# PSUM split as six single banks and one pair in two stages, and a low-rank turn in quarters

## What was changed

PSUM becomes one tensor of eight banks. In stages A and D the ring has six single banks, and every projection uses the same pair (banks 6 and 7); in B, C and E it stays at four banks and two pairs. In E the turn is issued in four quarters after j = 24, 26, 28, 30 instead of two halves after 23 and 26, the fourth `v2` after 27 instead of 28, and `rank` waits for the turn's tiles one by one. The rows of E's first tile are loaded into the four `xe` buffers, earlier; their statistics (`st`) and normalisation (`zn`) are spread over the last three recurrence tiles. In those tiles some of the last layer norm's steps (`post_d`, `fin_block`) come one or two steps later, and in E's first tile ScalarE's three `fin_block` are spread over j = 1, 5, 9.

```diff
-E_TURN, E_LAG, E_V2 = (23, 26), 4, (6, 12, 18, 28)
+E_TURN, E_LAG, E_V2 = (24, 26, 28, 30), 4, (6, 12, 18, 27)
...
+        holder = [None] * 8
+        ring, pairs, turns = [0], [4, 6], [0]
+
+        def take(key, first, size):
+            self.at[key] = first
+            self.prev[key] = []
+            for i in range(first, first + size):
+                if holder[i] is not None and holder[i] not in self.prev[key]:
+                    self.prev[key].append(holder[i])
+                holder[i] = key
+
+        def layout(single, pair):
+            ring[:], pairs[:] = range(single), pair
+            turns[0] = 0
...
+            take(key, ring[turns[0] % len(ring)], 1)
+            turns[0] += 1
...
+            take(key, pairs[pair], 2)
...
+        layout(6, (6, 6))
         turn(0)
...
+        layout(4, (4, 6))
         for g in range(GB, GC):
...
+        layout(6, (6, 6))
         for g in range(GD, GE):
...
+        layout(4, (4, 6))
         for g in range(GE, GEND):
...
     def free(self, e, key):
-        n = self.P.n[key] - 4
-        if n >= 0:
-            e.wait_ge(self.ra if self.P.by[n] == "act" else self.rv, self.P.count[n])
+        for old in self.P.prev[key]:
+            self.emptied(e, old)
...
     def rank(self, g):
-        k.emptied(e, ("t", g, 3))
         for r in range(2):
             key = ("p", g, r)
             k.free(e, key)
             for c in range(8):
+                if r == 0 and c % 2 == 0:
+                    k.emptied(e, ("t", g, c // 2))
...
         for g in range(GD + 1, GE):
                 if g > GD + 1:
                     if i == 0:
-                        self.post_d(g - 1, 2)
                         self.y_d(g - 1, 3)
                     if i == 1:
                         self.stp_d(g - 1, 3)
                     if i == 2:
+                        self.post_d(g - 1, 2)
+                    if i == 4:
                         self.post_d(g - 1, 3)
...
-            if n == GE:
-                self.st(n, 0)
-                self.st(n, 1)
+                if g + 1 == GE and i >= 6:
+                    self.zn(GE, i - 4)
+            if GE - g in (2, 3):
+                self.st(GE, 6 - 2 * (GE - g))
+                self.st(GE, 7 - 2 * (GE - g))
             if g + 1 < GE:
                 self.difference(g + 1)
                 self.mix(g + 1, "k", 0)
             else:
                 self.ev_turn(GE)
-            if n == GE:
-                self.zn(n, 0)
-                self.zn(n, 1)
             self.ro(g, 0)
...
-            if n == GE:
-                self.st(n, 3)
-                self.zn(n, 3)
+            if g + 2 == GE:
+                self.zn(GE, 0)
+                self.zn(GE, 1)
```

More of the change, by code:

```diff
@@ L59, in __init__ @@
     def __init__(self):
-        self.n, self.by, self.count = {}, [], []
-        self.m, self.pair, self.prev, self.full = {}, [], [], []
+        self.n, self.m, self.at, self.out, self.full, self.prev = {}, {}, {}, {}, {}, {}
         had = {"act": 0, "dve": 0}
-        last = {0: None, 1: None}
+        holder = [None] * 8
[10 more added lines that the diff above has]
+            turns[0] = 0
         def bank(key, by):
-            self.n[key] = len(self.by)
+            self.n[key] = len(self.n)
             had[by] += 1
-            self.by.append(by)
-            self.count.append(had[by])
+            self.out[key] = (by, had[by])
+            take(key, ring[turns[0] % len(ring)], 1)
+            turns[0] += 1
         def duo(key, pair):
[L72 to L76, removed]
+            self.m[key] = len(self.m)
+            self.full[key] = sum(key[0] == "down" for key in self.m)
+            take(key, pairs[pair], 2)
         def turn(g, part=0, of=1):
@@ L133, in __init__ @@
                 if j in E_TURN and g + 1 < GEND:
-                    turn(g + 1, E_TURN.index(j), 2)
+                    turn(g + 1, E_TURN.index(j), 4)
             if g + 1 < GEND:
@@ L289, in memory @@
         assert max(end_a, S + 28672) <= 212856, (end_a, S)
-        self.p1 = [nc.alloc_psum_tensor(f"p1_{i}", [128, TT], F32) for i in range(4)]
-        self.p2 = [nc.alloc_psum_tensor(f"p2_{i}", [128, D], F32) for i in range(2)]
+        self.p = nc.alloc_psum_tensor("p", [128, 8, TT], F32)
         c = self.cols
@@ L336, in bank, with duo @@
     def bank(self, key):
-        return self.p1[self.P.n[key] % 4]
+        return self.p[:, self.P.at[key], :]
+    def duo(self, key):
+        at = self.P.at[key]
+        return self.p[:, at:at + 2, :].rearrange("p b f -> p (b f)")
     def free(self, e, key):
-        n = self.P.n[key] - 4
-        if n >= 0:
-            e.wait_ge(self.ra if self.P.by[n] == "act" else self.rv, self.P.count[n])
+        for old in self.P.prev[key]:
+            self.emptied(e, old)
     def full(self, e, key):
@@ L347, in emptied @@
     def emptied(self, e, key):
[L348 to L357, removed]
+        if key in self.P.m:
+            e.wait_ge(self.r2, self.P.m[key] + 1)
+        else:
+            by, count = self.P.out[key]
+            e.wait_ge(self.ra if by == "act" else self.rv, count)
     def duo_full(self, e, key):
-        e.wait_ge(self.pd, self.P.full[self.P.m[key]])
+        e.wait_ge(self.pd, self.P.full[key])
     def z_done(self, e, g, b):
@@ L407, in x_loaded @@
             e.wait_ge(self.xaL[q % 16], 16 * (q // 16 + 1))
-        elif g > GE:
-            e.wait_ge(self.xeL[b], 16 * (g - GE))
+        elif g >= GE:
+            e.wait_ge(self.xeL[b], 16 * (g - GE + 1))
         else:
@@ L418, in x_of @@
     def x_of(self, g, b):
-        return self.xa[(4 * g + b) % 16] if g <= GB else self.xe[b] if g > GE else self.xin[b % 2]
+        return self.xa[(4 * g + b) % 16] if g <= GB else self.xe[b] if g >= GE else self.xin[b % 2]
     def fin_no(self, g, b):
@@ L449, in load_x @@
         k, e = self.k, self.e
-        if g > GE + 1:
+        if g > GE:
             k.z_done(e, g - 1, b)
-        elif g > GE:
-            k.z_done(e, GE, 3)
+        elif g == GE:
+            k.z_done(e, GD - 1, 3)
         elif b >= 2:
@@ L456, in load_x @@
         elif g > GB + 1:
-            k.z_done(e, GD - 1 if g == GE else g - 1, b + 2)
+            k.z_done(e, g - 1, b + 2)
         else:
@@ L462, in load_x @@
         k.stored(e, before, b)
-        if g > GE:
+        if g >= GE:
             e.dma_start(out=k.xe[b][:, :], in_=k.src(g, b)).then_inc(k.xeL[b], 16)
@@ L564, in run @@
         for g in range(GD + 1, GE):
+            if g + 3 == GE:
+                for b in range(4):
+                    self.load_x(GE, b)
             if g + 2 < GE:
@@ L567, in run @@
                     self.load_z(g + 2, b)
[L568 to L571, removed]
+            elif g + 1 == GE:
                 e.wait_ge(k.mr, 2 * (g - GD))
@@ L671, in run_a @@
                     e.wait_ge(k.eg, 2 * (g + 1))
-                k.duo_free(e, key)
+                k.free(e, key)
                 ps = k.duo(key)
@@ L804, in u2 @@
         if j == 0:
-            k.duo_free(e, ("q", g))
+            k.free(e, ("q", g))
         k.emptied(e, ("v1", g, j))
@@ L841, in run_e @@
                 if j in E_TURN and g + 1 < GEND:
-                    self.turn(g + 1, E_TURN.index(j), 2)
+                    self.turn(g + 1, E_TURN.index(j), 4)
                 if g > GE and j in E_V2:
@@ L1224, in state @@
         n = 8 * (g - GD) + i
-        e.wait_ge(k.rv, k.P.count[k.P.n[key]])
+        k.emptied(e, key)
         e.tensor_tensor_scan(k.ssq[i % 2][:, :], k.dec[:, i:i + 1].broadcast_to([128, TT]), k.kv[i % 2][:, :],
@@ L1276, in run_d @@
         for g in range(GD + 1, GE):
-            n = g + 2
             if g > GD + 1:
@@ L1322, in run_d @@
             self.stp_d(g, 1)
-            if n == GE:
-                self.st(n, 2)
-                self.zn(n, 2)
             self.ro(g, 2)
@@ L1611, in run_d @@
                         self.fin_block(g - 1, 1)
-                    if i == 2:
+                    if i == 3:
                         self.fin_block(g - 1, 2)
-                    if i == 5:
+                    if i == 6:
                         self.fin_block(g - 1, 3)
@@ L1640, in run_e @@
                              scale=1.0).then_inc(k.ra, 1)
-                if j == 3 and g == GE:
-                    for b in (1, 2, 3):
-                        self.fin_block(g - 1, b)
+                if j in (1, 5, 9) and g == GE:
+                    self.fin_block(g - 1, j // 4 + 1)
                 if j == 3 and g > GE + 1:
@@ L1820, in run_d @@
                 self.rq(g - 1, 3)
-            if g + 2 == GE:
-                self.rs(GE, 0)
-                self.rs(GE, 1)
+            if GE - g in (2, 3):
+                self.rs(GE, 6 - 2 * (GE - g))
+                self.rs(GE, 7 - 2 * (GE - g))
             if g + 1 == GE:
@@ L1835, in run_d @@
             self.rq(g, 1)
-            if g + 2 == GE:
-                self.rs(GE, 2)
             self.rq(g, 2)
-            if g + 2 == GE:
-                self.rs(GE, 3)
```

## The program it belongs to

```python
# 1 gate stage (A), then its MLP (B): eigenstate mixer with a gate
h    = concat(coupled complex decay scan of (xn @ w_in.T)) @ w_out.T
x1   = xn_in + sigmoid(xn @ w_gate.T + b_gate) * h
out1 = x1 + silu(layernorm(x1) @ w_mlp1.T + b) @ w_mlp2.T + b
# 2 gated MLP with int weights (C)
out2 = (silu(z @ wg.T) * (z @ wu.T)) @ wd.T
# 3 recurrence (D): token shift, then S_t = decay * S_{t-1} + k_t * v_t
k, v, r = xk @ Wk.T, xv @ Wv.T, sigmoid(xr @ Wr.T)
out3 = z + r * (S @ Wo.T)
# 4 low-rank MLP (E)
out4 = gelu(z @ U1 @ V1 + b1) @ U2 @ V2 + b2
```

## Baseline

| what | value |
|---|---|
| profiled execution, its own time | 3299.98 us |
| span of its slowest core | 3298.2 us |
| busy: TensorE, VectorE, ScalarE, GpSimd | 96%, 47%, 34%, 13% |
| VectorE busy in 2600 to 2700 us (recurrence) | 75.76 us of 100 |
| recurrence tile, first L772 to the next | 2621.18 to 2681.17 us; the last but one 2861.62 to 2930.04 us |
| gate-stage tile, start of one turn to the next | 182.67 to 210.81 us |
| in that tile: fourth projection (L678) starts; third multiply (L1063) runs | 209.94 us; 209.11 to 210.33 us |

### Its profile

How to read it: one execution, slowest core, us unless ns; L and a number is a source line. 1 busy time by engine, 2 the same in 40 slices (tenths; PEclk the granted TensorE clock), 3 DMA queues, 4 the chain that set the end, 5 groups by cost and what they waited for, 6 DMA issues and landing times.

```text
span 3298.2 us, 44913 instructions; the slowest of 8 cores (3291.9 to 3298.2 us)
## 1 busy us (share of the span) xinstructions
PE 3177.5 (96%) x15600; PEld 1470.5 (45%) x15600; DVE 1562.9 (47%) x2735; ACT 1109.7 (34%) x1606; POOL 431.9 (13%) x451
## 2 busy tenths in 40 slices
PE   5999999999999999999999999999999999989997
PEld 2444444444444444444444444444444444434443
DVE  7773322322232222343343333333257788786786
ACT  3554122212311221121121121211255666636665
POOL 3554111101111121000000000000000000011111
PEclk9999999999999999999999999999999999999998
DMA  6778412211221147621112112011722222264443
GB/s 170 193 196 169 126 59 82 103 58 64 83 102 58 52 128 156 131 86 58 36 71 74 36 71 74 36 64 68 138 81 74 90 88 88 93 153 141 158 156 128
DMA packets 89793, 329.29 MB, mean 100 GB/s; under 512 B 9955, under 2 KB 10339, under 8 KB 86502
## 3 DMA queue, kind: packets, MB, share of 16 engines
q1 hardware_dynamic: 55878, 193.63, 17.7%
q0 software_dynamic: 8640, 51.91, 9.9%
q10 hardware_dynamic: 25056, 80.89, 6.1%
HBM read 278.68 MB, written 99.61 MB: 115 GB/s over the span
## 4 chain that ended last, share of the span: by engine, by line
PE 78%; DVE 11%; issue 5%; ACT 3%; DMA 1%; POOL 1%; DVEq 0%; ACTq 0%; POOLq 0%; SPq 0%
PE p L722 22%; PE p L706 15%; PE p L693 15%; PE p L734 11%; PE p L663 3%; PE p L835 2%; PE p L808 2%; DVE ssq L1226 2%; PE p L610 2%; PE p L772 1%; DVE kv L1218 1%; DVE q L937 1%; DVE rbuf L1246 1%; PE p L820 1%; DVE q L938 1%
## 5 line engine op out<-in xcount | busy, mean ns | idle before, releaser
L722 PE MATMUL p<-xnT,cw 128*128 128x512 bf16 x3456 | 749.0, 380 | 3.0 <-DVE hc L1128 3.0
L722 PEld LDWEIGHTS p<-xnT,cw 128*128 128x128 bf16 x3456 | 338.4, 98 | 412.1 <-issue 5.5
L693 PE MATMUL p<-xnT,w_sb 128*128 128x512 bf16 x2304 | 498.7, 379 | 0.0
L706 PE MATMUL p<-w_sb,h 128*128 128x512 bf16 x2304 | 498.7, 379 | 0.0
L1457 ACT ACTIVATE res<-res,qnm 128x1024 f32<-128x1024 f32 x136 | 155.7, 1145 | 727.4 <-DVE res L953 726.4
L734 PE MATMUL p<-wd_sb,hc 128*128 128x512 bf16 x1728 | 374.4, 379 | 0.0
L1128 DVE SCALAR_TENSOR_TENSOR hc<-p,sg 128x512 bf16<-128x512 f32 x216 | 149.3, 692 | 473.3 <-PE p L722 473.3
L693 PEld LDWEIGHTS p<-xnT,w_sb 128*128 128x128 bf16 x2304 | 225.4, 98 | 271.8
L706 PEld LDWEIGHTS p<-w_sb,h 128*128 128x128 bf16 x2304 | 225.1, 98 | 269.7
L1540 ACT ACTIVATE sg<-p 128x512 f32<-128x512 f32 x216 | 129.0, 597 | 597.6 <-PE p L722 591.9
L1526 ACT ACTIVATE h<-p,cols_sb 128x512 bf16<-128x512 f32 x288 | 197.8, 687 | 326.4 <-PE p L693 322.3
(11 more groups left out here) (183 smaller groups left out, 3208.2 us busy)
## 6 DMA issues: line engine op xcount, KB each, us to landing
s_t<-res ACTq DMA_DIRECT2D x104, 512.0 KB, 2.6
res<-s_t SPq DMA_DIRECT2D x100, 512.0 KB, 4.2
xin<-s_t SPq DMA_DIRECT2D x54, 512.0 KB, 4.5
res<-xs SPq DMA_DIRECT2D x40, 512.0 KB, 6.7
x1r<-x_t SPq DMA_DIRECT2D x36, 512.0 KB, 7.4
w_sb<-w POOLq DMA_DIRECT2D x32, 512.0 KB, 11.8
xin<-x_t SPq DMA_DIRECT2D x32, 512.0 KB, 6.9
out<-res ACTq DMA_DIRECT2D x32, 512.0 KB, 2.8
```

What stands on the lines that cost most here:

```text
L693: ins = e.matmul(k.bank(key)[:, :], k.w1[:, i, c, :], x[:, c, :], start=(c == 0), stop=(c == 7))
L706: ins = e.matmul(ps[:, TT * h:TT * h + TT], hh, k.w2[:, c, TT * h:TT * h + TT], start=(c == 0), stop=(c == 31))
L722: ins = e.matmul(k.bank(key)[:, :], k.cw[:, s, c, :], x[:, c, :], start=(c == 0), stop=(c == 7))
```

## Forecast, written ahead of the run

TensorE, busy 96% of the span, was taken to bound the kernel. Recurrence +20 us, gate stage about -10, low-rank stage about 0 with -4 for its first tile: +6 us, so 3306 us, 8 in 10 between 3289 and 3322.

## On the chip

Change in run time: +0.66%.

The changed kernel takes 1.0066 times the time before, interval 1.0042 to 1.009: 3320.51 and 3322.61 us against a median of 3299.89 us. Ratios and times here leave out runs in which one or both dies of the chip were slowed down, and in the one trace that has such a die a core of the other die is shown.

What follows compares the result with a forecast made beforehand.

Steps and rivals of the forecast that it cites:

- The main cause: Recurrence: the second projection waits for VectorE to empty the single pair, about 5.3 to 5.7 us in each of seven tiles.
- The size of it: Recurrence: about +4 us in six tiles, some 4 us gained in the seventh; +20 us in all.
- old waits: Recurrence: TensorE's waits, about 2.5 us a tile, go away; gate stage: 13.2 us of waits for ScalarE go.
- The matmuls behind the wait: Recurrence: a stop of that length may cost clock, 1.6 us more a tile.
- The spread statistics: Recurrence, seventh tile, 68.4 us before: spreading the next stage's statistics gains some 4 us.
- The gate stage: 13.2 us of waits go, but the fourth projection waits for a multiply and moves up less: about -10 us.
- The low-rank stage: Quarters about 0, with -4 us for the first tile's start.
- the quarters: Low-rank turn: TensorE's waits go, but VectorE empties the first quarter late and the last copies come later: about 0.

## Review

### Why the prediction named the right wait and set its cost too low

**The main cause, forecast and found.** The forecast was that with one pair of banks for every projection the second projection of a recurrence tile must wait 5.3 to 5.7 us for VectorE's multiply of the first, which stands behind the next tile's difference and a mix. It waited 5.58 us in five of seven tiles, 42.7 us in all seven. This is the cause of the slower kernel: with the recurrence alone back on two pairs and four single banks, and all else of the change kept, the stage fell from 554.1 to 521.1 us and the kernel to 0.9951 (0.9928 to 0.9975) of the time before, while the whole change took 1.0066 (1.0042 to 1.009). With one pair and four single banks there the stage still took 550.8 us, so the missing pair is what costs. With one pair kept and only that multiply moved ahead of the difference and the mix, the stage took 543.6 us.

The Trainium skill, "Trainium Kernel Development and Optimization", Best Practices, says that regular gaps can mean that buffer space has run out. This trace agrees: the gap comes in seven of the eight tiles, and goes when the second pair is back.

**The size of it: +20 us forecast for the recurrence, +32.0 measured on the slowest core** (549.9 to 554.1 us on the eight cores, against 522.0 to 522.4). The forecast added six tiles at +4 us, a seventh at -4 and nothing else. Measured were +33.0 us in the first six tiles, -3.3 in the seventh, +2.5 ahead of the first tile's gate matmuls and -0.2 at the end.

- A slip in the sum. A wait of 5.3 to 5.7 us, less 2.5 us of old waits, is 2.8 to 3.2 us, and not the 2.5 that the forecast went on with.
- The matmuls behind the wait. The forecast took 1.6 us a tile from a row of eight matmuls behind a 7.09 us wait. Behind the new waits 16 matmuls took 5.7 to 6.2 us instead of 3.62, so 2.1 to 2.6 us a tile; in the tile shown the granted clock stood at 0.50 for 4.4 us. Behind the 7.09 us wait it had been at 0.51 for 3.4 us only, so the row of one wait did not give the size of the others. With these two terms mis-sized, the first five tiles grew by 4.5 to 5.8 us each, where 4 was forecast.
- The spread statistics. The forecast let them gain 4 us in the seventh tile and put nothing on the tiles that receive them. The seventh gained 3.3, but the sixth grew by 7.7, about 2.7 more than its neighbours, because the statistics put ahead of the difference there waited 5.49 us for a load (on four of the eight cores under 4 us, which left TensorE's wait at 5.6 to 5.9 us; this is read from the trace, no run was made on it).
- The start of the stage, left out of the sum, grew by 2.5 us. With six single banks TensorE comes to the next tile's operands earlier, and a single wait of 4.9 us for a mix took the place of several short ones (with four single banks and one pair that wait was 1.8 us). VectorE's last step of that mix began 34.9 us behind the start of the stage, as before the change, so the wait itself cost nothing. But the 16 matmuls behind it took 3.57 and 2.74 us for eight each instead of 1.89, and that is the 2.5 us.

The Trainium skill, "TensorE: Matmul & The Clock Gate", section "HAM oscillation — how this bites in real kernels", describes a kernel that falls to half clock at each recurring wait. This trace agrees: the granted clock went to 0.50 behind the 5.58 us wait.

**The gate stage: -10 us forecast, -8.0 measured; that it came so near is in part luck.** The forecast took off 13.2 us of waits for ScalarE to empty the turn's banks, and let the fourth projection of a tile wait for the third's multiply. Both are there: the old waits went, and the new ones are 5.5 us behind the first tile. Two larger terms were left out, and they stand against each other. The old waits had also slowed the matmuls, so that from the second tile on the stage became 15.7 us shorter, 6.7 of them busy time. And in the first tile the second projection waits 8.6 us for a late multiply, after which all comes 7.7 us later. With the gate stage alone back on two pairs both are undone, and the next stage began at 287.75 us again, against 279.91.

**The low-rank stage: about 0 for the quarters and -4 us for its first tile forecast.** Measured from the first matmul with U1 to the next tile's, the first tile fell from 39.0 to 35.7 us. The rest grew by 2.1 us in seven tiles: TensorE now waits 10.2 us, where it waited 1.2, for VectorE to copy out the product with U1 behind the last quarter, while two other waits fell from 5.6 and 10.0 us to 1.4 and 6.3. The quarters were not run apart; this is read from the traces.

**The sum.** 6 us were forecast, as 3306 us with 0.45 on slower, and 20.5 us of span measured; the times of 3320.51 and 3322.61 us lie on either side of the upper end of the stated range, 3289 to 3322. The side was the likeliest one, the mechanism held, and the size was short by the four terms in the recurrence.

### What to carry to other kernels

When buffers are counted anew, ask for each one who empties it and where that instruction stands in its engine's fixed order: here the second pair covered one late reader in a tile, in the recurrence and in the first tile of the gate stage. A wait of 4 to 8 us on TensorE cost more than its length here, so price it with the slower matmuls behind it, and from more than one row. Idle time of an engine is room for more work only if the data of that work are already there. And before a small difference between two traces is explained, look at the other cores: one of 2.3 us here was a slow load on one core.

### What the runs showed that was not expected

- The price of the fallen clock depends on more than the length of the wait. With VectorE's first multiply moved ahead, the same wait of 4.07 us was followed by 16 matmuls that took 5.04 us in one tile and 6.26 in the one before, against 3.62; a wait of 7.09 us cost 1.6 us, one of 5.58 us 2.0 to 2.3. With the recurrence back on two pairs, waits of 1.43 us ahead of 16 matmuls left them at 3.61, but in the gate stage of the kernel before, two waits of 0.93 and 0.96 us behind a turn were followed by 16 matmuls in 5.30 us, at a granted clock of 0.55.
- A longer ring can cost time: with one pair, the recurrence took 549.9 to 554.1 us on the eight cores with six single banks and 546.4 to 550.8 with four. At the start of the stage TensorE's several short waits became one of 4.9 us, and the matmuls behind it were slower.
